# DeepFM on one core: x's rounding moved from ScalarE to VectorE, and seven columns of embeddings fetched row by row

**Profile.** How to read it: one execution, slowest core, us unless ns; L and a number is a source line. 1 busy time by engine, 2 the same in 40 slices (tenths; PEclk the granted TensorE clock), 3 DMA queues, 4 the chain that set the end, 5 groups by cost and what they waited for, 6 DMA issues and landing times. The chain is left out here.

```text
span 277.7 us, 4613 instructions
## 1 busy us (share of the span) xinstructions
PE 240.3 (87%) x1168; PEld 189.2 (68%) x1168; DVE 126.9 (46%) x329; ACT 73.7 (27%) x133; POOL 195.3 (70%) x211
## 2 busy tenths in 40 slices
PE   0168559999999879999799979999799999999896
PEld 0135437788787657888488867887488887877685
DVE  2878654756831713336150713336051634254544
ACT  2446433424120301214030401213130222113151
POOL 4777777777777777777777777777777777777400
PEclk9999997999999999999999999999999999999999
DMA  6799997354334432343334342443334332432200
GB/s 188 252 237 254 299 307 152 25 90 47 33 25 35 30 31 26 28 30 37 31 25 29 37 31 25 30 30 33 30 28 31 26 28 26 30 27 26 21 2 2
DMA packets 13026, 18.56 MB, mean 67 GB/s; under 512 B 5300, under 2 KB 6712, under 8 KB 13000
## 3 DMA queue, kind: packets, MB, share of 16 engines
q0 software_dynamic: 6496, 6.77, 29.3%
q10 hardware_dynamic: 3312, 7.90, 8.6%
q1 hardware_dynamic: 3192, 3.60, 4.8%
HBM read 18.25 MB, written 0.00 MB: 66 GB/s over the span
## 5 line engine op out<-in xcount | busy, mean ns | idle before, releaser
L324 POOL DMA_INDIRECT emb<-in_table,rows x203 | 194.4, 958 | 64.4 <-issue 61.0
L369 PE MATMUL acc<-w_hi,x_hi 128*128 128x512 f32 x208 | 88.7, 426 | 2.2 <-ACT x_hi L615 2.2
L369 PE MATMUL acc<-w_lo,x_hi 128*128 128x512 f32 x208 | 83.2, 400 | 0.0
L377 PE MATMUL acc<-w_hi,x_lo 128*128 128x512 f32 x208 | 67.6, 401 | 0.0
L802 DVE TENSOR_TENSOR x_lo<-xT,x_hi 128x256 fp32r<-128x256 f32 (+1 forms) x58 | 22.9, 396 | 95.5 <-ACT x_hi L615 95.2
L615 ACT ACTIVATE x_hi<-xT 128x256 fp32r<-128x256 f32 (+1 forms) x58 | 20.9, 361 | 150.4 <-PE xT L351 127.1
L351 PE MATMUL xT<-ident,emb 128*128 128x128 f32 x104 | 22.1, 285 | 32.1 <-DMA emb<-in_table,rows 32.1
L369 PEld LDWEIGHTS acc<-w_hi,x_hi 128*128 128x128 f32 x208 | 39.8, 191 | 13.4 <-ACT x_hi L615 5.7
L377 PEld LDWEIGHTS acc<-w_hi,x_lo 128*128 128x128 f32 x208 | 39.3, 190 | 10.0 <-DVE x_lo L802 0.7
L369 PEld LDWEIGHTS acc<-w_lo,x_hi 128*128 128x128 f32 x208 | 39.9, 192 | 6.1
L351 PEld LDWEIGHTS xT<-ident,emb 128*128 128x128 f32 x104 | 13.1, 142 | 43.1 <-DMA emb<-in_table,rows 27.2
(11 more groups left out here) (99 smaller groups left out, 189.8 us busy)
## 6 DMA issues: line engine op xcount, KB each, us to landing
raw<-in_W ACTq DMA_DIRECT2D x15, 512.0 KB, 5.5
emb_early<-in_table SPq DMA_DIRECT2D x256, 0.3 KB
raw<-in_table SPq DMA_DIRECT2D x256, 0.3 KB
emb<-in_table,rows POOLq DMA_INDIRECT x203, 3.3
raw<-in_table ACTq DMA_DIRECT2D x128, 0.3 KB
raw<-in_W SPq DMA_DIRECT2D x3, 512.0 KB, 5.6
emb<-in_w_num SPq DMA_DIRECT2D x1, 504.8 KB, 4.5
raw<-in_v_num SPq DMA_DIRECT2D x1, 416.0 KB, 3.3
```

The lines of the kernel that those rows point to most:

```text
L324: pool.indirect_dma_start(emb[p][:, f * ROW:(f + 1) * ROW], None, table, bass.IndirectOffsetOnAxis(ap=rows[p][:, f:f + 1], axis=0),).then_ ...
L369: pe.matmul(acc[p][h][:, :], x_hi[slot(t, p, g)][:, n * P:(n + 1) * P], w[:, k, h * BANK:(h + 1) * BANK], start=False, stop=False)
L377: mm = pe.matmul(acc[p][h][:, :], x_lo[slot(t, p, g)][:, n * P:(n + 1) * P], w1_hi[:, k, h * BANK:(h + 1) * BANK], start=False, stop=ends ...
```

**Old kernel.**

- median of 3 runs: 278.67 us (278.66 to 279.52)
- the profiled execution's own time: 279.53 us
- its span: 277.7 us
- TensorE busy: 240.3 us (87%)
- GpSimd busy: 195.3 us (70%), 203 gathers
- VectorE busy: 126.9 us (46%)
- ScalarE busy: 73.7 us (27%)
- granted TensorE clock: 0.994 of full speed

**Task.**

```python
N_NUM, N_FIELDS, VOCAB, K, HIDDEN = 13, 26, 12500, 64, [1024, 512, 256]
fid = jnp.arange(N_FIELDS)[None, :]
lin = bias + x_num @ w_num + lin_cat[fid, x_cat].sum(axis=1)
vn = x_num[:, :, None] * v_num[None, :, :]
vc = v_cat[fid, x_cat]
v = jnp.concatenate([vn, vc], axis=1)
sum_v = v.sum(axis=1)
interactions = 0.5 * (sum_v * sum_v - (v * v).sum(axis=1)).sum(axis=1, keepdims=True)
deep_in = jnp.concatenate([x_num, vc.reshape(vc.shape[0], -1)], axis=1)
h = jax.nn.relu(deep_in @ W1 + b1)
h = jax.nn.relu(h @ W2 + b2)
h = jax.nn.relu(h @ W3 + b3)
return lin + interactions + h @ Wo + bo
```

**Patch.** VectorE now makes `x_hi` as well as `x_lo` from tile 2 on, by a `tensor_copy` right ahead of the subtraction; only the last tile's groups 5 and up stay with ScalarE. ScalarE's list for a tile becomes two long stretches of row fetches, 27 rows after the first two parts of h1 and 31 rows after the squares and `bring_home`, 58 rows a tile instead of 32. Field 25 of tiles 4 and 7 joins the columns fetched by rows: there are seven of them and 201 gathers instead of 203. SyncE fetches four columns whole and 80 rows of the last one, ScalarE two columns and the other 48 rows. Tile 1's code is split off as `tile_one` and does what it did.

```diff
--- before.py
+++ after.py
@@ -56,9 +56,12 @@
 LATE_TURNS = (3, 4)
 PIECE = 256
 GATHERED = 16
-ALONE = [(2, FIELDS - 1), (3, FIELDS - 1), (5, FIELDS - 1), (6, FIELDS - 2), (6, FIELDS - 1)]
+ALONE = [(2, FIELDS - 1), (3, FIELDS - 1), (4, FIELDS - 1), (5, FIELDS - 1), (6, FIELDS - 2), (6, FIELDS - 1),
+         (7, FIELDS - 1)]
 EARLY_ALONE = 2
-BY_SP = len(ALONE) - 1
+BY_SP = (0, 1, 3, 4)
+BY_ACT = (2, 5)
+SHARED = 6
 ROW_BYTES = 4 * ROW
 ALONE_OF = {t: [c for c, (u, _) in enumerate(ALONE) if u == t] for t in sorted({u for u, _ in ALONE})}
 RUN = 32
@@ -67,11 +70,13 @@
 GATHERED_FIELDS = FIELDS - len(ALONE_FIELDS)
 SPLIT_FIELD = 4 * SPLIT_GROUP
 FINE_ORDER = [*range(SPLIT_FIELD), *range(FIELDS - 2, FIELDS), *range(SPLIT_FIELD, FIELDS - 2)]
-BATCH_ROWS = RUN
 BATCHES_TO_VECTORS = 2
 BATCHES_TO_NUMBERS = 4
 BATCHES_BEFORE = {4: 2, 5: 5, 6: 7, 7: 10}
-ACT_ROWS = {0: 12, 1: 10, 4: 10}
+SHARED_BY_SP = 2 * RUN + RUN // 2
+FIRST_AWAY = 27
+SECOND_AWAY = 31
+X_BY_VECTOR = 2
 
 
 def deepfm(nc, table, x_cat, x_cat_alone, x_num_rows, x_num, v_num, w_num, W1, W2, W3, vectors, out):
@@ -96,7 +101,7 @@
         num_sq = sb("num_sq", [P, TILES])
         ident = sb("ident", [P, P])
         cat = sb("cat", [P, TILES * FIELDS], I32)
-        wrap = sb("wrap", [P, TILES * FIELDS], I32)
+        wrap = sb("wrap", [P, max(TILES * FIELDS, len(ALONE) * RUN)], I32)
         first_row = sb("first_row", [P, FIELDS], I32)
         rows_alone = sb("rows_alone", [RUNS, len(ALONE) * RUN], I32)
         emb_early = sb("emb_early", [P, EARLY_ALONE * ROW])
@@ -219,6 +224,9 @@
         def group_no(t, g):
             return t * GROUPS + fine_before(t) + g
 
+        def x_uses(t, g):
+            return t * (GROUPS - 1) + fine_before(t) + g + 1
+
         def blocks(t):
             return FINE_BLOCKS if isinstance(t, int) and t in FINE else BLOCKS
 
@@ -247,16 +255,15 @@
 
         table_bytes = table.bitcast(U8).rearrange("n e -> (n e)")
 
-        def load_alone(engine, kind, n0, n1):
-
-            c, b = divmod(n0, P)
-            q, i = divmod(b, RUN)
+        def load_alone(engine, kind, c, b0, b1):
+
+            q, i = divmod(b0, RUN)
             found = nc.values_load_multi_w_load_instructions(
-                rows_alone[q:q + 1, c * RUN + i:c * RUN + i + n1 - n0], engines=[kind], min_val=0,
+                rows_alone[q:q + 1, c * RUN + i:c * RUN + i + b1 - b0], engines=[kind], min_val=0,
                 max_val=(len(ALONE_FIELDS) * VOCAB - 1) * ROW_BYTES,
                 skip_runtime_bounds_check_because="VectorE clamps the row numbers")[1]
-            for j, at in enumerate(found):
-                engine.dma_start(emb_alone(c, c + 1)[b + j:b + j + 1, :].bitcast(U8),
+            for b, at in enumerate(found, b0):
+                engine.dma_start(emb_alone(c, c + 1)[b:b + 1, :].bitcast(U8),
                                  table_bytes[bass.ds(at, ROW_BYTES)].unsqueeze(0)).then_inc(alone_loaded[c], 16)
 
         block = ctx.enter_context(nc.Block())
@@ -275,28 +282,27 @@
                 sp.dma_start(*chunk_source(j)).then_inc(chunk_loaded[chunk_slot(j)], 16)
             load_xnum(1, 1)
             sp.wait_ge(rows_alone_ready, 1)
-            done = 0
-            while done < BATCHES_TO_VECTORS * BATCH_ROWS:
-                load_alone(sp, mybir.EngineType.SP, done, done + BATCH_ROWS)
-                done += BATCH_ROWS
+            runs = [(c, b, b + RUN) for c in BY_SP for b in range(0, P, RUN)]
+            for run in runs[:BATCHES_TO_VECTORS]:
+                load_alone(sp, mybir.EngineType.SP, *run)
             sp.dma_start(vectors_all[:, :], vectors.to_broadcast((P, H2 + H3))).then_inc(vectors_loaded, 16)
-            while done < BATCHES_TO_NUMBERS * BATCH_ROWS:
-                load_alone(sp, mybir.EngineType.SP, done, done + BATCH_ROWS)
-                done += BATCH_ROWS
+            for run in runs[BATCHES_TO_VECTORS:BATCHES_TO_NUMBERS]:
+                load_alone(sp, mybir.EngineType.SP, *run)
             sp.wait_ge(w_lo_ready, CHUNKS)
             sp.dma_start(vnum_all, v_num.to_broadcast((P, N_NUM * K))).then_inc(num_loaded, 16)
             sp.dma_start(xnum_rows, x_num_rows).then_inc(num_loaded, 16)
 
-            late = done
+            late, done = runs[BATCHES_TO_NUMBERS:], 0
             for t in range(2, TILES):
-                while t in BATCHES_BEFORE and done < late + BATCHES_BEFORE[t] * BATCH_ROWS:
-                    load_alone(sp, mybir.EngineType.SP, done, done + BATCH_ROWS)
-                    done += BATCH_ROWS
+                for run in late[done:BATCHES_BEFORE.get(t, 0)]:
+                    load_alone(sp, mybir.EngineType.SP, *run)
+                done = max(done, BATCHES_BEFORE.get(t, 0))
                 sp.wait_ge(xnum_ready, t - 1)
                 load_xnum(t, t % 2)
-            while done < BY_SP * P:
-                load_alone(sp, mybir.EngineType.SP, done, done + BATCH_ROWS)
-                done += BATCH_ROWS
+            for run in late[done:]:
+                load_alone(sp, mybir.EngineType.SP, *run)
+            for b in range(0, SHARED_BY_SP, RUN):
+                load_alone(sp, mybir.EngineType.SP, SHARED, b, min(b + RUN, SHARED_BY_SP))
             sp.wait_ge(y_ready, TILES)
             sp.dma_start(out, y[:, :]).then_inc(stored, 16)
             sp.wait_ge(stored, 16)
@@ -614,9 +620,6 @@
                         act.wait_ge(acc_done[1], t)
                 act.activation(x_hi[s][:, 0:n], xT[s][:, 0:n], ACT.Copy).then_inc(x_hi_ready, 1)
 
-            def x_uses(t, g):
-                return t * (GROUPS - 1) + fine_before(t) + g + 1
-
             def take_h1(t, p):
                 act.wait_ge(acc_done[0], t + 1)
                 act.activation(h1[:, 0:BANK], acc[p][0][:, :], ACT.Copy).then_inc(h1_taken[0], 1)
@@ -631,13 +634,23 @@
                 act.activation(sq_out.rearrange("b (k e) -> b k e", e=P), pairs(p, 0, KB)[:, :, 1:1 + P],
                                ACT.Square, accum_out=emb_sq[:, :]).then_inc(sq_done, 1)
 
-            def fetch(t, g):
-
-                n = (t - 2) * RUN + sum(ACT_ROWS[a] for a in ACT_ROWS if a < g)
-                if n < P:
-                    if n == 0:
-                        act.wait_ge(rows_alone_ready, 1)
-                    load_alone(act, mybir.EngineType.Activation, BY_SP * P + n, BY_SP * P + n + ACT_ROWS[g])
+            away = [(c, b) for c in BY_ACT for b in range(P)] + [(SHARED, b) for b in range(SHARED_BY_SP, P)]
+
+            def fetch(n0, n1):
+
+                while n0 < min(n1, len(away)):
+                    c, b = away[n0]
+                    n = min(RUN - b % RUN, n1 - n0)
+                    load_alone(act, mybir.EngineType.Activation, c, b, b + n)
+                    n0 += n
+
+            def first_away(t):
+                n = (t - X_BY_VECTOR) * (FIRST_AWAY + SECOND_AWAY)
+                fetch(n, n + FIRST_AWAY)
+
+            def second_away(t):
+                n = (t - X_BY_VECTOR) * (FIRST_AWAY + SECOND_AWAY) + FIRST_AWAY
+                fetch(n, n + SECOND_AWAY)
 
             def bring_home(t, p):
 
@@ -650,40 +663,42 @@
                 act.activation(emb[p][:, ALONE[cs[0]][1] * ROW:], emb_alone(cs[0], cs[-1] + 1),
                                ACT.Copy).then_inc(alone_home, 1)
 
-            def tile(t, p, first=False):
+            def tile_one(t, p):
                 def split_chunks(n):
-                    if first:
-                        for j in chunks_before(GROUPS + n):
-                            split_hi(j)
+                    for j in chunks_before(GROUPS + n):
+                        split_hi(j)
 
                 take_h1(t - 1, 1 - p)
                 h_part(3 * t - 2, hT[:, :], hT_hi[0][:, :])
                 h_part(3 * t - 1, xT[slot(t, p, 1)][:, :], hT_hi[1][:, :])
                 split_chunks(0)
                 x_part(t, p, 0)
-                if not first:
-                    fetch(t, 0)
                 split_chunks(1)
                 x_part(t, p, 1)
-                if not first:
-                    fetch(t, 1)
                 split_chunks(2)
                 x_part(t, p, 2)
                 h_part(3 * t, hT[:, :], hT_hi[0][:, :])
                 split_chunks(3)
                 x_part(t, p, 3)
-                if first:
-                    act.wait_ge(w_lo_ready, CHUNKS)
-                else:
-                    act.wait_ge(squares_ready, t - 1)
+                act.wait_ge(w_lo_ready, CHUNKS)
                 squares(1 - p)
-                x_part(t, p, 4)
+                for g in range(4, len(blocks(t))):
+                    x_part(t, p, g)
+
+            def tile(t, p):
+                take_h1(t - 1, 1 - p)
+                h_part(3 * t - 2, hT[:, :], hT_hi[0][:, :])
+                h_part(3 * t - 1, xT[slot(t, p, 1)][:, :], hT_hi[1][:, :])
+                first_away(t)
+                h_part(3 * t, hT[:, :], hT_hi[0][:, :])
+                act.wait_ge(squares_ready, t - 1)
+                squares(1 - p)
                 if t in ALONE_OF:
```

(38 more changed lines are left out.)

**Forecast.** The gather stream was taken to set the pace from tile 2 on, with TensorE nearly as full. Gains of 1.25 + 0.72, about 2.0 us, less 0.1 us for ScalarE's late copy, gave 278.67 - 1.9 = 276.8 us, range 275.7 to 278.6.

**Effect.** Change in run time: +1.3%.

The change made the kernel slower: 282.8 us (median of 4 runs, 281.48 to 283.87) against 279.1 us (278.66 to 280.72) in the same comparison, a ratio of 1.0134 with a 95% interval of 1.0111 to 1.0157. The profiled execution took 282.2 us, its span is 280.2 us; the spans of the two profiles differ by 2.5 us, less than the medians do.

What follows compares the result with a forecast made beforehand.

Steps and rivals of the forecast that it cites:

- two gathers less: Tiles 4 and 7: one gather fewer each; 1.25 us plus TensorE's last 0.72 us of waiting, about 2.0 us gained.
- VectorE's roundings cause no stall: VectorE, some seven more roundings a tile at 0.4 us each: no stall expected, as it idles over half the time.
- 31 rows take ScalarE 11 to 13 us: ScalarE after tile 6's squares: 31 rows take 11 to 13 us; copy maybe 0 to 2 us late, 0.1 us taken.
- The price of 0.36 us a row: SyncE's time for a row fetch, 23.23 us for 64 rows, given beside the estimate for ScalarE's 31 rows.
- the way to the slower side: Every tile: costlier register reads overrun both stretches, TensorE starts 1 to 2 us late; 280.5 us, slower by over 0.3% 0.12.

**Why the prediction was wrong.**

The prediction was 276.8 us, 1.9 us faster; the changed kernel took 282.8 us against 279.1, 3.7 us slower, outside the range of 275.7 to 278.6.

**The main cause.** ScalarE comes late to its copy of layer 1's first half of h, because the row fetches ahead of it, and above all the reads of row numbers into registers in them, take longer than the tile leaves room for. TensorE waits for that copy: 5.4 us in four tiles, 3.1 us of it in one, followed by an estimated 1.7 us lost at a lower granted clock. With the row numbers of the second stretch of 31 rows a tile not read, and all its 31 DMAs still issued, the same kernel took 277.39 us, a ratio to the kernel before of 0.9935 (0.9914 to 0.9957). With that stretch made one or two DMAs it took 277.48 us (ratio 0.9945).

**Step: two gathers less are worth about 2.0 us at the end, 1.25 us and the 0.72 us that TensorE still waits.** Right in mechanism and nearly in size. With the stretch out of the way, the last tile's closing matmuls (layer 2) begin at 264.14 us instead of 266.14 us in the profiles, and the median gain is 1.7 us (279.15 to 277.48). No run takes the two gathers out and changes nothing else. In the changed kernel itself TensorE was ahead by 1.8 us as late as 203.74 us.

**Step: VectorE's roundings cause no stall.** Right. With the roundings moved and nothing else gained or loaded the kernel took 278.9 us, ratio 0.9992 (0.998 to 1.0005). A rounding takes 0.40 us on VectorE, and TensorE waited for none of them.

**Step: 31 rows take ScalarE 11 to 13 us, so the copy comes 0 to 2 us late in tile 6 only, worth 0.1 us.** This step failed. From the end of the squares to the copy it was 15.1 us in tile 5 (191.52 to 206.62) and 13.9 us in tile 6 (224.64 to 238.56). The issues from first to last took 11.8 and 12.8 us of that, as forecast; what was left out of the sum stands ahead of them, 3.3 and 1.1 us, and is the first read of row numbers. The price of 0.36 us a row came from 64 rows that SyncE fetched in 23.23 us. That time runs from first issue to last, so it holds one of the two reads that those rows need. The reads of the kernel before (duration in ns, min/median/max; ACTq is ScalarE's queue, SPq SyncE's) show what one costs:

```profile
L254 SPq TENSOR_LOAD <-rows_alone x16: 2051/2118/2310, 4.8 to 203.2; - x16
L254 ACTq TENSOR_LOAD <-rows_alone x12: 961/1175/2372, 79.5 to 194.7; - x12
```

With both reads SyncE's price is (23.23 + 2.12) / 64 = 0.40 us a row, and the issue alone (23.23 - 2.12) / 64 = 0.33 us. ScalarE's 31 rows are then 10.2 us of issues and two reads, since they straddle a row of the number table. What those reads took could not be had from SyncE's. The longest one stands in tile 5 of the changed kernel, the first line; the second line is the read in the same tile of the kernel before:

```profile
L261 ACTq TENSOR_LOAD <-rows_alone x1: 5135/5135/5135, 189.6 to 189.6; - x1
L254 ACTq TENSOR_LOAD <-rows_alone x1: 2358/2358/2358, 194.7 to 194.7; - x1
```

The read of 23 row numbers at 189.6 us took 5.1 us. It began beside the squares and ended at 194.7, and the first row was issued at 194.81. In the chain of waits its last 3.1 us are called "issue", time in which nothing in the profile is waited for, and look like a pause. The kernel before had the same ahead of only ten rows: a read of 2.4 us, from 194.7 to 197.1. It was in the trace when the prediction was made and was not put into the sum. Why this read takes so long isn't settled. With the first stretch made short it still took 5.1 us (5086 ns), and with one number read instead of 23 it took 0.46 us.

**What the prediction left out: tile 5.** It looked for lateness only in tile 6. There the copy came about 1.5 us after TensorE was ready for it, inside the forecast 0 to 2 us, though TensorE waited 1.2 us for it where 0.1 us was allowed. In tile 5 the same copy came 3.9 us late (against the place that the copy has before TensorE's next matmul in the kernel before) and TensorE waited 3.1 us. There the first stretch of 27 rows overran as well, its first read alone taking 4.0 us: ScalarE made `hT_hi`, the rounding of the turned h, at 189.35 us, 13.92 us after its last work and directly behind its own issues, although TensorE had turned h by 187.2 us. The squares then started 2 us late and the second stretch too. Made short, either stretch brings the kernel below the one before: 277.48 us without the second, 277.99 us without the first. That is why a wait of 1 us cost little and one of 3 us in one tile cost the gain and more. The prediction had named long reads and an overrun of both stretches as the way to the slower side, at 280.5 us, and gave a slower kernel 0.12. So the mechanism was named, but its chance and its price were too low, it was put in every tile where it struck mostly in one, and the clock was no term of it.

**What isn't separated.** The 1.7 us at the lower clock are read from the windows of one profile, and no run holds the wait and leaves the clock. The run with one number read for a run of rows has the same mean granted clock (0.975, against 0.976) at 277.39 us, which shows that falls of the clock earlier in the span cost little, not that this one does. The medians differ by 3.7 us and the two profiles by 2.5 us of span; no trace of a slower execution shows the rest.

**What to carry to other kernels.**

Work that a profile doesn't count as busy (issues of DMAs, reads into registers) fills an engine as any other; before more of it goes on an engine, add up its whole list for each tile, with the reads ahead of each group of issues taken from that engine's own rows in that tile, and compare it with the time until the next thing on the list that another engine waits for. A group of issues in a timeline spans first to last issue: the read ahead of it has to be added. Here 58 rows a tile filled ScalarE so far that a gain of about 2 us became a loss of 3.7 us.

**What the runs showed of the hardware that was not expected.**

How many row numbers a read brings doesn't settle what it takes. SyncE's reads of 32 took 2.1 us in the median, and a read of one number took ScalarE 0.46 us at the least. Yet ScalarE's read of 23 numbers in tile 5 took 5.1 us and one of 20 numbers 1.5 us in the same kernel, and in the kernel before reads of ten numbers took 1.2 us in one place of a tile and 2.4 us in another. From the changed kernel and the kernel before:

```profile
L261 ACTq TENSOR_LOAD <-rows_alone x1: 1542/1542/1542, 132.8 to 132.8; - x1
L254 ACTq TENSOR_LOAD <-rows_alone x1: 1177/1177/1177, 181.1 to 181.1; - x1
```

The Trainium skill, page "DMA: Bandwidth & Descriptors", "Latency and other measured facts", gives a floor of about 0.6 us for `tensor_load`; the single read here is shorter, and the measurement decides.

The same idle time didn't always lower the clock. After a wait of 1.89 us that ended at 104.19 us the changed kernel shows 0.50 from 105 to 108 us; after a wait of 1.78 us that ended at 104.17 us the kernel before shows 1.00 in the same stretch.
